# A two-layer graph network: two of the four block loads of x issued behind the read-back of the probabilities

## What was changed

`load_blocks` already takes the parts to load; the step now calls it with the first two ahead of `fold_prob` and with the other two behind it. In the steps without a graph c+2 nothing changes.

```diff
@@ step(p, c) of SyncE
                     wait(sp, x_bo_set, p + c + 1)
                     load(p, c + 2)
                     wait(sp, xT_made, p + c + 1)
-                    load_blocks(p, c + 2)
+                    load_blocks(p, c + 2, range(2))
                 fold_prob(p, c)
+                if there(c + 2):
+                    load_blocks(p, c + 2, range(2, P // Q))
                 wait(sp, masks_set, J * (p + c) - J)
                 wait(sp, mask_n_set, T * J * (p + c) + T * J)
                 if there(c + 2):
```

## What the kernel has to compute

```python
# layer 0
Q, K, V = x @ Wq, x @ Wk, x @ Wv
sc = einsum('bld,bmd->blm', Q, K) * scale
sc = where(adj == 0, -inf, sc)          # rows without any edge: 0
x = layer_norm(x + (softmax(sc) @ V) @ Wo + bo) * gamma + beta
# layer 1
for j in (1, 2):
    mask = (adj == j); weight = mask / (mask.sum(-1) + 1e-13)
    direct_j = einsum('bnm,bmd->bnd', weight, x)
x = layer_norm(relu(concat(direct_1, direct_2) @ W + b) + x) * gamma1 + beta1
```

## Baseline

| what | value |
|---|---|
| median of 3 runs | 360.84 us (360.3 to 362.55) |
| the profiled execution: its time, its span | 360.91 us, 359.1 us |
| busy share of the span: TensorE, VectorE, ScalarE, GpSimd | 97%, 93%, 92%, 86% |
| chain that ended last: TensorE, read-back's landing, issues of x blocks (L259) | 68%, 3%, 2% of the span |
| landing after issue, median: store of the probabilities, read-back, x blocks | 2.1, 2.2, 2.4 us |
| stores of the probabilities start at, last six steps | 268.33, 278.47, 289.58, 299.70, 310.52, 321.51 us |

### Its profile

How to read it: one execution, slowest core, us unless ns; L and a number is a source line. 1 busy time by engine, 2 the same in 40 slices (tenths; PEclk the granted TensorE clock), 3 DMA queues, 4 the chain that set the end, 5 groups by cost and what they waited for, 6 DMA issues and landing times.

```text
span 359.1 us, 10078 instructions
## 1 busy us (share of the span) xinstructions
PE 347.4 (97%) x2626; PEld 331.8 (92%) x2626; DVE 333.9 (93%) x1101; ACT 330.2 (92%) x840; POOL 307.6 (86%) x387
## 2 busy tenths in 40 slices
PE   7999999999999999999999999999999999999991
PEld 6998999999999999999999999999999999999881
DVE  2888889999999999999999999999999999989896
ACT  3678899999999999999999999999999999989973
POOL 0266588999999999999999999999999989989976
PEclk9999999999999999999999999999999999999997
DMA  7869466986767666666767667676757668763203
GB/s 203 234 120 162 105 173 157 176 200 164 182 177 188 171 175 175 175 183 165 190 173 172 168 175 191 163 190 173 189 148 188 176 169 183 183 158 91 61 0 118
DMA packets 134983, 58.75 MB, mean 164 GB/s; under 512 B 101168, under 2 KB 134960, under 8 KB 134960
## 3 DMA queue, kind: packets, MB, share of 16 engines
q1 hardware_dynamic: 133312, 57.31, 63.3%
q10 hardware_dynamic: 1648, 1.18, 1.0%
HBM read 34.60 MB, written 15.47 MB: 139 GB/s over the span
## 4 chain that ended last, share of the span: by engine, by line
PE 68%; ACT 8%; POOL 6%; SPq 5%; DMA 5%; issue 4%; DVE 3%; DVEq 0%; POOLq 0%; ACTq 0%
PE bank L386 15%; PE bank L382 15%; PE bank L383 15%; PE bank L439 11%; PE bank L463 3%; PE bank L459 3%; PE bank L458 3%; DMA prob_blocks<-prob_scratch 3%; SPq L259 2%; ACT square L676 2%; POOL y L1286 1%; ACT prob L707 1%; ACT y L663 1%; POOL rstd L1272 1%; DMA wq_s<-in_L_gnn_Wq_dram 1%
## 5 line engine op out<-in xcount | busy, mean ns | idle before, releaser
L663 ACT ACTIVATE y<-y,affine 128x256 f32<-128x256 f32 x122 | 66.3, 594 | 3.1 <-POOL affine L1278 3.1
L383 PE MATMUL bank<-w_hi,nb_hi 128*128 128x256 f32 x248 | 64.3, 281 | 0.0
L382 PE MATMUL bank<-w_lo,nb_hi 128*128 128x256 f32 x248 | 64.1, 281 | 0.0
L676 ACT ACTIVATE square<-y,ln_sum 128x256 f32<-128x256 f32 x122 | 61.3, 503 | 1.8 <-DVE y L964 0.3
L1315 POOL TENSOR_TENSOR x_bo<-x_s,bo_r 128x512 f32<-128x512 f32 x32 | 41.4, 1294 | 13.8 <-DMA bo_r<-in_L_gnn_bo_dram 10.4
L923 DVE TENSOR_SCALAR_CACHE_REDUCE mask_n<-adj_s 128x256 bf16<-128x256 int32 x128 | 51.2, 407 | 0.3
L386 PE MATMUL bank<-w_hi,nb_lo 128*128 128x256 f32 x248 | 49.8, 282 | 0.2 <-DVE nb_lo L909 0.2
L1272 POOL TENSOR_TENSOR rstd<-var_eps,minus_half 128x2 f32<-128x2 f32 x64 | 44.6, 697 | 5.0
L383 PEld LDWEIGHTS bank<-w_hi,nb_hi 128*128 128x128 f32 x248 | 46.7, 188 | 0.0
L382 PEld LDWEIGHTS bank<-w_lo,nb_hi 128*128 128x128 f32 x248 | 46.6, 188 | 0.0
L1302 POOL TENSOR_TENSOR h_lo<-h,h_hi 128x512 fp32r<-128x512 f32 x31 | 40.2, 1298 | 5.9 <-ACT h_hi L735 5.7
(11 more groups left out here) (160 smaller groups left out, 1235.3 us busy)
## 6 DMA issues: line engine op xcount, KB each, us to landing
adj_s<-in_adj_dram SPq DMA_DIRECT2D x32, 256.0 KB, 3.0
x_s<-in_x_dram SPq DMA_DIRECT2D x32, 256.0 KB, 2.9
x_blocks<-in_x_dram SPq DMA_DIRECT2D x126, 64.0 KB, 2.4
out_dram<-y SPq DMA_DIRECT2D x31, 256.0 KB, 2.2
prob_scratch<-prob SPq DMA_DIRECT2D x27, 256.0 KB, 2.1
prob_blocks<-prob_scratch SPq DMA_DIRECT2D x108, 64.0 KB, 2.2
mask_t<-mask_n SPq DMA_TRANSPOSE x64, 2.9
w_s<-in_L_gnn_W_dram SPq DMA_DIRECT2D x1, 512.0 KB, 5.2
```

Of the source, the lines that this page charges most:

```text
L382: pe.matmul(dst, a_hi, b_lo, start=(n == 0), stop=False)
L383: pe.matmul(dst, a_hi, b_hi, start=False, stop=False)
L663: act.activation(y, y, ACT.Identity, bias=affine[:, g % 2, layer, 0, t:t + 1], scale=affine[:, g % 2, layer, 1, t:t + 1]).then_inc(norm_se ...
L676: act.activation(square[:, T * layer + t, :], ends(layer, g)[t][:, 0:D] if g >= late(layer) else y[:, t, :], ACT.Square, scale=-float(D), ...
```

## Expected

The prediction took TensorE's matmul stream to bound the loop, with the read-back round ending last only after it. Waits shrinking about 1.5 us, partly taken back by TensorE, left 1.0 us: 360.84 - 1.0 = 359.8 us, range 358.6 to 361.4 us.

## Timing with the edit

Run time stayed within half a per cent, down by 0.35%.

The changed kernel takes 359.51 us (median of 14 runs, 359.0 to 361.33) against 360.93 us (14 runs, 360.08 to 362.77): ratio 0.9965, with a 95% interval of 0.9952 to 0.9979, so 1.4 us faster, 0.8 to 1.7 us by the interval. The profiled execution took 360.12 us, with a span of 358.3 us.

The account below looks back on a forecast made before the run.

Parts of the forecast that it names:

- the last steps: After the loop: the round from scores over store and read-back to the next scores ends last; VectorE waits 2.2 us.
- The loop keeps 10.40 us, bound by TensorE: From about 42 to 261 us: the matmul stream sets each 10.40 us step, so an earlier read-back buys nothing.
- The last x blocks come 2 us later and still have some 2.3 us of slack: In a loop step: last x block issued about 200.3 instead of 198.3 us, landed at 202.7, read at 205.0 us.
- The read-back starts 0.7 us earlier in a loop step: In a loop step: it starts at about 197.7 us, once the store has landed, against 198.44 us before.
- the 0.5 to 1.0 us forecast: After the loop: the read-back is issued 0.5 to 1.0 us earlier, three times.
- VectorE's waits of 2.2 us shrink by about 1.5 us: After the loop: VectorE's waits for the probabilities, 2.2 us in three places, shrink by about 1.5 us.
- TensorE's 10.40 us takes some of it back, so 1.0 us is left: After the loop: TensorE's own 10.40 us takes back part of the 1.5 us, leaving a gain of 1.0 us.
- The way to the slower side, late x blocks holding 25 steps by 0.2 us,: Later x blocks meet mask transposes, land over 4 us after issue: 366 us; chance of over 1% slower 0.07.

## Review

### Why the prediction was right, and which sizes were off

The main cause of the 1.4 us: SyncE's issues, one after the other at about 0.49 us each, held the read-back of the probabilities in the last steps, and the change takes two of them from its front. Three measurements show it. Two small issues of 8 KB put back in front of the read-back, with the moved loads left behind it, bring the kernel from 0.9965 to 1.0016 (0.9995 to 1.0038) of the time before; in that trace waits of 1.9 us for other things add to it. Two such issues added to the kernel before, in the straight-line steps alone, make it 0.68% slower (0.44% to 0.93%); in that trace one pair took 2.28 instead of 0.92 us, which is part of it. And two of the four x loads cut from 64 to 8 KB, with the issues left in place, leave it at 1.0000 (0.9978 to 1.0022).

The forecast put the wait down to the last steps as such. The traces show a second condition: at graphs 26 and 29, where 1.84 of the 2.16 us of waiting stood, the last of the four loads of the read-back landed 3.63 us after its issue instead of 2.2 us in the median; by subtraction neither wait (0.65 and 1.19 us) would have been there without these 1.4 us. With the change graph 26's landed after 2.5 us and graph 29's after 3.59 us.

- *The loop keeps 10.40 us, bound by TensorE.* Right. Six of its steps took 62.38 us before and after, TensorE busy in all of it. The read-back is up to 0.98 us earlier there and nobody waits for it in either trace; in the trace of before it landed, from graph 10 to graph 25, 6.7 to 7.1 us after the store's start and VectorE read it 7.2 or 7.8 us after. With the change made only in the loop and ahead of it, the kernel took 0.9993 (0.9975 to 1.0011) of the time before.
- *The last x blocks come 2 us later and still have some 2.3 us of slack.* Right: they are issued by 200.3 us on the clock of the trace before (200.62 - 0.30), as forecast, and no wait for x blocks appears in the last steps. (From the forecast's own start of the read-back, 197.7 us, they would have come at about 200.6 us; the read-back was earlier.) With two small issues added to the changed kernel VectorE waited once for them in the last steps, 0.5 us.
- *The read-back starts 0.7 us earlier in a loop step.* The size was off: 0.98 us. The estimate added the store's median landing of 2.1 us to the end of its issue and made that the limit, 2.46 us after the store's start. But landings count from the start of an issue, so the 0.36 us of the issue were counted twice: the limit was some 2.1 us, and the read-back started 2.17 us after the store. In the last steps the gain was 0.97, 0.76, 1.03 and 0.43 us for graphs 26 to 29, about the 0.5 to 1.0 us forecast. There the store's landing sets the start in all four: it came after 2.2, 2.2, 2.6 and 2.5 us, and the read-back started after 2.18, 2.19, 2.60 and 2.52 us. A third load moved would have won nothing more in them.
- *VectorE's waits of 2.2 us shrink by about 1.5 us.* Somewhat more: to 0.3 us, by 1.9 us.
- *TensorE's 10.40 us takes some of it back, so 1.0 us is left.* That some is taken back is right: 1.9 us less of waiting gave 1.08 us in the trace. That TensorE is what takes it back is not shown; its own idle time in these steps fell by 0.48 us. The 0.5 us for it had no measurement behind it, and it came to 0.8 us, which made up for the 0.4 us that the waits shrank more. That the sum came out near is luck in part. By the times it is 1.4 us (0.8 to 1.7), and the forecast of 1.0 us lies inside.
- *The way to the slower side, late x blocks holding 25 steps by 0.2 us,* did not come: the loop is the same to 0.01 us.

The Trainium skill, DMA: Bandwidth & Descriptors, section "Issuing engines are not separate DMA queues", says that starting transfers from several engines saves only the sequencer's time for initiating them, "which is usually small relative to the DMA itself". In this case's trace it is not that small: one issue is 0.49 us of the 2.4 us until its 64 KB have landed, and four in a row are 1.96 us.

Open stays how much the bytes add: with the two loads cut to 8 KB one trace's last steps were 0.65 us shorter, while the times put it between 0.8 us faster and 0.8 us slower. It also shows how far a single trace can be trusted: the 1.08 us of the change rest on one trace of each kernel, and the halves of the change, each made alone, gave 0.14 and 0.29 us in theirs. The 1.4 us rest on the repeated times. Nor is it settled whether the change helps at the start of the loop: in three of the five traces with four issues ahead of the read-back there, VectorE waited once or twice for one of graphs 5 to 9 (0.56 to 0.93 us each), and in the two with two issues ahead never.

### What to carry to other kernels

In a queue that issues in order, put the transfer on which the next step waits ahead of those with a step of slack; what each one in front delays it by is its issue time, here about 0.49 us for 8 KB as for 64 KB; what its bytes add was not resolved. Read the gain from the stretch where that transfer ends last: 26 of the 32 graphs carry the early read-back, and only the last few repay it; in the loop the matmuls fill every step and nobody waits for the block. Stop when the transfer's own precondition is what it waits for: here the store's landing, which two moved loads had reached. And look at when such a transfer lands as well as when it starts: two of the three waits stood where one load landed 1.4 us late.

### What the runs showed of the hardware

- An issue costs the same for 8 KB as for 64 KB (0.97 and 0.96 us for two), and both land 2.2 us after the start of the issue, in the median of the kernel with the small loads. The Trainium skill, DMA: Bandwidth & Descriptors, section "Anatomy of one DMA — SWDGE (gpsimd) path", states a fixed cost of about 2.0 us for transfers issued from GpSimd; the 2.2 us of these, issued from SyncE, come close to it.
- Issues in the straight-line steps are sometimes longer: two small ones took 2.28 us at graph 28 where they took 0.92 us at graphs 27 and 29, and four issues of a read-back 2.67 instead of 1.93 us. In the traces both overlap a transfer of 16 KB on an instruction queue, from 304.24 to 305.73 us and from 301.53 to 302.60 us. The last loads of a read-back that landed after 3.0 to 4.1 us instead of 2.2 us, in eleven cases of seven traces, have such a transfer beside them too. Which of them holds which was not tested.
- The start of the kernel varies more than the change moves: graph 4's store, ahead of every changed issue, started between 48.58 and 50.04 us in the seven profiles. So single traces were compared from graph 24's store on, and the totals by the repeated times.
